# Handing a unit's two PSUM banks to VectorE and ScalarE in opposite order in the rotary stage of an attention and mixture-of-experts kernel

## The chip, the cores and the metric

One Trainium2 chip, all 8 cores, one launch. Each core computes 1024 of the 8192 tokens and runs the same program; no core waits for another in the stage that is changed. The metric is the device time of the slowest core, in microseconds.

## The reference

One transformer layer on `x` of shape (4, 2048, 2048). Attention part, on the layer-normed input:

```
q_lat  = h @ Wq_down.T + bq_down             # (.., 512)
kv_lat = h @ Wkv_down.T + bkv_down           # (.., 512)
q_half = q_lat @ Wq_up.T + bq_up             # (.., 1024)
q = concat([q_half, rotary(q_half)])         # (.., 2048), 16 heads of 128
k = the same from kv_lat with Wk_up, bk_up
v = kv_lat @ Wv_up.T + bv_up
rotary(x) = concat([x1*cos - x2*sin, x1*sin + x2*cos])   # x1, x2: halves of x
x = x + softmax(q k^T / sqrt(128)) v @ Wo.T + bo
```

A feed-forward part follows: layer norm and RMS norm, a router with the best two of 8 experts, the experts, and one shared expert.

## The kernel before, in words

Each core works out the keys and values of a whole sequence (2048 tokens) and the queries of its own 1024 tokens. The program is written out by hand: one function for each engine holds that engine's instructions in order, and semaphores are the only ties between engines. The stages are: layer norm, transposes and latents (to 173 us), **the up-projections with the rotation** (to 274 us), the rest of V (to 322 us), attention (to 596 us), the output projection and routing, the shared expert, the experts' gate and up products, the experts' down products and the mix.

The stage around the change has 24 units. Unit `u` is `b, j = divmod(u, 4)`: block `b` is 512 tokens (blocks 0 and 1 of the queries, 2 to 5 of the keys) and `j` names a pair of heads, `j` and `j + 4`, the two halves `x1` and `x2` that the rotation mixes. A unit's way:

- TensorE, `up(u)` (L1100 to L1111): eight matmuls of 128x512 into two PSUM banks, first half in bank `u % 2 * 2`, second half in the next. So two units' bank pairs are in turn, and `up(u)` waits until VectorE (`rope_rd`) and ScalarE (`sq_ready`) are through with unit `u - 2`. Behind `up(u)` stand `norms(u - 1)` (L1113 to L1120, two matmuls with one output row, which add up squared norms) and, for the first 8 units, two V chunks (L1129, L1132) that ScalarE evacuates (L692).
- ScalarE (L694 to L709): for each half `w`, in order, the unrotated head to SBUF (L702, Identity with bias) and its square (L705), which increments `sq_ready`.
- VectorE (L848 to L867): four products with `cos` and `sin`, two from each half's bank, into four buffers `rsc[u % 2]` (L863, L864 from the first half; L866, L867 from the second). The first two wait for ScalarE's first square, the last two for its second, so an engine never reads a bank while the other does. Every fourth unit, ahead of these, VectorE reduces the norms' row (L846), which waits for all eight norm matmuls of the block before.
- GpSimd, `rotated(u)` (L420 to L426): the difference and the sum of the four buffers, to the rotated heads. VectorE waits for it two units later (`rope_done`). Between units GpSimd issues DMAs that cast later weights to bf16 (L404), after units 1, 3, 5, 7, 10, 13, 16, 19 and 22.

Behind unit 23 VectorE waits for GpSimd's last result (L869), writes the ones column of V (L871), and evacuates V chunks 16 to 63 (L881) while TensorE makes them (L1129). Later the output weights `WoT` are loaded by GpSimd's queue when half of attention is done (L443), and first used at L1217.

The core of the order before, on VectorE:

```
e.wait_ge(self.sq_ready, 2 * u + 1)
...
e.scalar_tensor_tensor(rsc[0][:, :], xa, ba, c_t, ALU.add, ALU.mult)
e.scalar_tensor_tensor(rsc[1][:, :], xa, ba, s_t, ALU.add, ALU.mult)
e.wait_ge(self.sq_ready, 2 * u + 2)
```

Of the kernel before, what the change touches and what calls it, by code (L numbers as in the profile page):

```python
# [14 lines left out]
ALU = mybir.AluOpType  # L15
# [83 lines left out]
class Kernel:  # L99
# [264 lines left out]
    def gpsimd_program(self, e):  # L364
# [55 lines left out]
        def rotated(u):  # L420
            b, j = divmod(u, 4)
            out, col = (self.q_h, b * 512) if b < 2 else (self.K_h, (b - 2) * 512)
            rsc = self.rsc[u % 2]
            e.wait_ge(self.rope_rd, u + 1)
            e.tensor_sub(out[8 + j][:, col:col + 512], rsc[0][:, :], rsc[2][:, :]).then_inc(self.rope_done, 1)
            e.tensor_add(out[12 + j][:, col:col + 512], rsc[1][:, :], rsc[3][:, :]).then_inc(self.rope_done, 1)  # L426

# [3 lines left out]
        for u in range(24):  # L431
            rotated(u)
            if u in (1, 3, 5, 7, 10, 13, 16, 19, 22):
                to_bf16(n)
                n += 1
# [194 lines left out]
    def scalar_program(self, e):  # L630
# [58 lines left out]
        def v_out(v):  # L689
            grp, tc, out, b = self.v_chunk(v)  # L690
            e.wait_ge(self.v_done, v + 1)
            e.activation(out, self.bank(b).rearrange("p (h x) -> p h x", x=P), AF.Identity).then_inc(self.va_out, 1)  # L692

        for u in range(24):  # L694
            b, j = divmod(u, 4)
            out, bias, cols = (self.q_h, self.bqup, slice(b * 512, (b + 1) * 512)) if b < 2 else (
                self.K_h, self.bkup, slice((b - 2) * 512, (b - 1) * 512))
            halves = [self.bank(u % 2 * 2 + w) for w in range(2)]
            e.wait_ge(self.up_done, u + 1)
            for w in range(2):  # L700
                jj = j + 4 * w
                e.activation(out[jj][:, cols], halves[w], AF.Identity, bias=bias[:, jj:jj + 1])  # L702
                if u >= 2:
                    e.wait_ge(self.norm_done, 2 * (u - 2) + w + 1)
                e.activation(self.sq[u % 2 * 2 + w][:, :], halves[w], AF.Square,  # L705
                             bias=bias[:, jj:jj + 1]).then_inc(self.sq_ready, 1)
            if u < 8:
                v_out(2 * u)
                v_out(2 * u + 1)  # L709
# [85 lines left out]
    def vector_program(self, e):  # L795
# [48 lines left out]
        def block_max(b):  # L844
            e.wait_ge(self.norm_done, 8 * (b + 1))
            e.tensor_reduce(self.nrow[0:1, b:b + 1], self.PS[0:1, 7 * 512:8 * 512], AX.X, ALU.max).then_inc(self.max_out, 1)  # L846

        for u in range(24):  # L848
            b, j = divmod(u, 4)
            bias, col = (self.bqup, b * 512) if b < 2 else (self.bkup, (b - 2) * 512)  # L850
            w = slice(col, col + 512)
            c_t, s_t = self.cos[j % 2][:, w], self.sin[j % 2][:, w]
            xa, xb = (self.bank(u % 2 * 2 + k) for k in range(2))
            ba, bb = bias[:, j:j + 1], bias[:, j + 4:j + 5]
            if u < 2:
                e.wait_ge(self.trig_done, 1 + 2 * (u + 1))
            if j == 0 and b >= 1:
                block_max(b - 1)
            e.wait_ge(self.sq_ready, 2 * u + 1)
            if u >= 2:  # L860
                e.wait_ge(self.rope_done, 2 * (u - 1))
            rsc = self.rsc[u % 2]
            e.scalar_tensor_tensor(rsc[0][:, :], xa, ba, c_t, ALU.add, ALU.mult)  # L863
            e.scalar_tensor_tensor(rsc[1][:, :], xa, ba, s_t, ALU.add, ALU.mult)  # L864
            e.wait_ge(self.sq_ready, 2 * u + 2)
            e.scalar_tensor_tensor(rsc[2][:, :], xb, bb, s_t, ALU.add, ALU.mult)  # L866
            e.scalar_tensor_tensor(rsc[3][:, :], xb, bb, c_t, ALU.add, ALU.mult).then_inc(self.rope_rd, 1)  # L867
        block_max(5)
        e.wait_ge(self.rope_done, 48)  # L869
        for i in range(2):  # L870
# [46 lines left out]
        for tc in range(8):  # L917
# [5 lines left out]
            for nsl in range(4):  # L923
                w = slice(nsl * 512, (nsl + 1) * 512)
# [135 lines left out]
    def tensor_program(self, e):  # L1060
# [39 lines left out]
        def up(u):  # L1100
            b, j = divmod(u, 4)
            lat, W, col = (self.q_latT, self.W3, b * 512) if b < 2 else (self.kv_latT, self.W4, (b - 2) * 512)
            if u >= 2:
                e.wait_ge(self.rope_rd, u - 1)
                e.wait_ge(self.sq_ready, 2 * (u - 1))
            for w in range(2):
                jj = j + 4 * w
                for k in range(4):
                    ins = e.matmul(self.bank(u % 2 * 2 + w), W[:, k * QHW + jj * P:k * QHW + (jj + 1) * P],  # L1109
                                   lat[k][:, col:col + 512], start=(k == 0), stop=(k == 3))  # L1110
            ins.then_inc(self.up_done, 1)  # L1111
# [10 lines left out]
        def v_part(v):  # L1122
            grp, tc, out, b = self.v_chunk(v)
            last = v - 3 if v < 32 else v - 4
            if last >= 0 and v not in range(32, 36):
                eng, n = self.v_evac(last)
                e.wait_ge(self.va_out if eng == "act" else self.vd_out, n)
            for k in range(4):
                ins = e.matmul(self.bank(b), self.kv_latT[k][:, tc * P:(tc + 1) * P],  # L1129
                               self.W5[:, k * H + grp * 512:k * H + (grp + 1) * 512], start=(k == 0), stop=(k == 3 and grp > 0))  # L1130
            if grp == 0:
                ins = e.matmul(self.bank(b), self.ones_bf[0:1, :], self.bv_row[0:1, :], start=False, stop=True)  # L1132
            ins.then_inc(self.v_done, 1)
# [4 lines left out]
        for u in range(24):  # L1138
            up(u)
            if u >= 1:  # L1140
                norms(u - 1)
            if u < 8:
                v_part(2 * u)
                v_part(2 * u + 1)
        norms(23)
        for v in range(16, 32):
            v_part(v)
        e.wait_ge(self.rope_rd, 24)
        e.wait_ge(self.sq_ready, 48)
        for v in range(32, 64):  # L1150
            v_part(v)
# [333 lines left out]
```

## Time and profile before

| | us |
|---|---|
| median of 3 runs | 1536.39 |
| lowest, highest | 1534.25, 1538.68 |
| the profiled execution, its time | 1535.03 |
| its span (slowest core, first to last instruction) | 1533.2 |
| spans of the 8 cores | 1517.1 to 1533.2 |
| TensorE busy | 1359.5 |
| VectorE, ScalarE, GpSimd busy | 488.4, 600.1, 280.4 |

The profile is of one execution on its slowest core, core 0. Engines: PE is TensorE (PEld its weight loads), ACT ScalarE, DVE VectorE, POOL GpSimd, SP the sync engine. A matmul's row of 0.38 us is longer than the 0.21 us in which the next one follows, since matmuls overlap; the other engines' instructions overlap by a few hundredths too, so both the start-to-start time and the duration are needed. An arrow in brackets gives the idle time ahead of an instruction and what ended it.

### The profile page before, as it was taken

To read this page: it belongs to the slowest core of one execution; us is meant where nothing else is said; L and a number is where in the kernel's file an instruction comes from. 1 tells how busy PE (TensorE), PEld (TensorE's weight loads), DVE (VectorE), ACT (ScalarE), POOL (GpSimd) and SP (SyncE) were. 2 spreads that over 40 slices of the span, in tenths; PEclk is the share of its full clock that TensorE was granted. 3 is DMA by queue.
4 is the path that set the end of the run, shared out by engine and by line. 5 is a ranking of instruction groups with operands and counts; after the bars stand their busy time and mean duration, and the time that the engine had idled before them with its cause. 6 is when DMAs were issued, how large, how long until landed. Compare 5 with 4: busy or idle time off the path is not lost.

```text
span 1533.2 us, 29994 instructions; the slowest of 8 cores (1517.1 to 1533.2 us)
## 1 busy us (share of the span) xinstructions
PE 1359.5 (89%) x9574; PEld 806.8 (53%) x9693; DVE 488.4 (32%) x1003; ACT 600.1 (39%) x848; POOL 280.4 (18%) x313
## 2 busy tenths in 40 slices
PE   1786797899999999999899899999999989998884
PEld 1343332356666665454344597777777764443331
DVE  5575168741111112655311231111111110140415
ACT  4444577159999995333100241111111112222120
POOL 2000158200000201311050100000000004344241
PEclk9889899999999999999899999999999999999997
DMA  9999965899999999565789999999999999999998
GB/s 228 233 164 153 110 101 100 106 112 110 110 112 168 189 140 141 173 185 147 150 191 209 183 164 189 172 195 191 183 194 192 199 318 322 325 298 312 299 321 266
DMA packets 72234, 293.45 MB, mean 191 GB/s; under 512 B 12184, under 2 KB 16280, under 8 KB 49312
## 3 DMA queue, kind: packets, MB, share of 16 engines
q0 software_dynamic: 36240, 159.32, 65.2%
q1 hardware_dynamic: 31392, 118.50, 24.6%
q10 hardware_dynamic: 4464, 13.71, 2.7%
q8 instruction: 96, 1.57, 0.4%
q14 instruction: 42, 0.34, 0.1%
HBM read 377.86 MB, written 97.55 MB: 310 GB/s over the span
## 4 chain that ended last, share of the span: by engine, by line
PE 63%; DMA 16%; issue 8%; DVE 6%; ACT 4%; POOL 1%; SPq 1%; another core or an unknown queue 0%; ACTq 0%; DVEq 0%; POOLq 0%
PE PS L1332 22%; PE PS L1167 8%; PE PS L1187 7%; PE PS L1282 6%; PE PS L1217 6%; PE PS L1129 4%; DMA ring<-wgu 4%; PE PS L1080 3%; DMA eo<-eo_st,eid 3%; DMA g<-eo 3%; DMA x_in<-x_full 3%; DMA out<-bt 2%; PE PS L1109 2%; ACT A_T L720 1%; DVE stats L804 1%
## 5 line engine op out<-in xcount | busy, mean ns | idle before, releaser
L1332 PE MATMUL PS<-ring,hTs 128*128 x2944 | 370.0, 272 | 12.3 <-DMA ring<-wgu 7.3
L1332 PEld LDWEIGHTS PS<-ring,hTs 128*128 128x128 bf16 x2944 | 282.6, 97 | 90.1 <-issue 27.9
L720 ACT ACTIVATE A_T<-PS,ebias 128x1024 bf16<-128x1024 f32 x256 | 262.0, 1113 | 51.1 <-PE PS L1167 50.3
L777 ACT ACTIVATE sg<-PS 128x128 f32<-128x128 f32 x184 | 51.1, 278 | 321.5 <-PE PS L1332 321.5
L1332 PE MATMUL PS<-ring,a_sp 128*128 x628 | 157.9, 390 | 19.1 <-DMA ring<-w_bf 12.2
L1187 PEld LDWEIGHTS PS<-V,A_T 128*128 128x128 bf16 x2048 | 134.6, 97 | 62.2 <-issue 9.4
L1187 PE MATMUL PS<-V,A_T 128*128 128x129 bf16 x2048 | 159.5, 220 | 1.7 <-issue 1.3
L1037 DVE TENSOR_TENSOR at<-sg,PS 128x128 bf16<-128x128 f32 x184 | 53.0, 288 | 328.6 <-ACT sg L777 326.9
L1167 PE MATMUL PS<-q,K 128*128 128x512 bf16 x462 | 140.9, 377 | 12.6 <-issue 7.2
L519 POOL DMA_INDIRECT eo<-eo_st,eid x92 | 93.0, 1011 | 203.1 <-issue 102.8
L791 ACT ACTIVATE eo_st<-PS 128x512 f32<-128x512 f32 x92 | 54.9, 597 | 173.3 <-PE PS L1332 121.7
L1080 PE MATMUL PS<-xT,W 128*128 128x512 bf16 x373 | 95.8, 417 | 29.0 <-ACT xT L656 24.8
L1332 PEld LDWEIGHTS PS<-ring,a_sp 128*128 128x128 bf16 x644 | 64.4, 100 | 99.6 <-issue 29.3
L1217 PE MATMUL PS<-WoT,aoT 128*128 128x512 bf16 x496 | 113.1, 379 | 2.6 <-DVE aoT L906 1.8
L1282 PE MATMUL PS<-hT,ring 128*128 128x512 bf16 x501 | 111.9, 381 | 2.3 <-issue 0.9
L451 POOL DMA_DIRECT2D ring<-wgu x56 | 30.0, 540 | 360.6 <-PE PS L1332 306.2
L1282 PEld LDWEIGHTS PS<-hT,ring 128*128 128x128 bf16 x512 | 50.1, 98 | 62.9 <-issue 4.5
L1080 PEld LDWEIGHTS PS<-xT,W 128*128 128x128 bf16 x384 | 39.8, 105 | 80.2 <-issue 47.5
L896 DVE RECIPROCAL r<-PS 128x4 f32<-128x4 f32 x32 | 5.8, 182 | 228.2 <-PE PS L1187 228.2
L1217 PEld LDWEIGHTS PS<-WoT,aoT 128*128 128x128 bf16 x512 | 48.6, 98 | 55.6 <-issue 1.7
L1129 PE MATMUL PS<-W,kv_latT 128*128 128x512 bf16 x250 | 62.3, 400 | 4.6 <-DVE V L881 4.2
L1055 DVE SCALAR_TENSOR_TENSOR bt<-g,wts,bt 128x512 f32<-128x512 f32 x32 | 24.0, 750 | 115.9 <-issue 62.2
(193 smaller groups left out, 1289.9 us busy)
## 6 DMA issues: line engine op xcount, KB each, us to landing
ring<-wgu POOLq DMA_DIRECT2D x56, 1024.0 KB, 24.7
ring<-w_bf SPq DMA_DIRECT2D x44, 1024.0 KB, 16.1
w_bf<-wdn POOLq DMA_DIRECT2D x32, 1024.0 KB, 28.4
x_in<-x_full SPq DMA_DIRECT2D x16, 1024.0 KB, 10.5
g<-eo SPq DMA_DIRECT2D x56, 256.0 KB
w_bf<-wgu POOLq DMA_DIRECT2D x8, 1024.0 KB, 27.5
x_t<-x_full SPq DMA_DIRECT2D x8, 1024.0 KB, 10.5
WoT<-woT POOLq DMA_DIRECT2D x1, 8192.0 KB, 95.9
```

Source lines behind the costliest of these rows:

```text
L519: e.indirect_dma_start(out=d[f"eo{q}"][:, :], in_=self.eo_st[h % 6][:, :], out_offset=bass.IndirectOffsetOnAxis(ap=self.eid[:, s:s + 1], a ...
L720: e.activation(self.A_T[:, third], self.PS[:, half], AF.Exp, bias=self.ebias[:, 0:1], scale=SCL).then_inc(self.exp_out, 1)
L777: e.activation(self.sg[g % 2][:, :], self.bank(g % 4, P), AF.Silu).then_inc(self.silu_out, 1)
L791: e.activation(self.eo_st[h % 6][:, :], self.bank((h + 8 * (h // NSLOT)) % 8), AF.Identity).then_inc(self.eo_evac, 1)
L1037: e.tensor_mul(self.at[n % 2][:, i * P:(i + 1) * P], self.sg[g % 2][:, :], self.bank(g % 4, 2 * P)[:, P:2 * P]).then_inc(self.at_ready, 1)
L1080: ins = e.matmul(self.bank(4 + s % 4), W[:, k * LAT + mm * P:k * LAT + (mm + 1) * P], self.xT[g % 2][:, k * 512:(k + 1) * 512], start=(k = ...
L1129: ins = e.matmul(self.bank(b), self.kv_latT[k][:, tc * P:(tc + 1) * P], self.W5[:, k * H + grp * 512:k * H + (grp + 1) * 512], start=(k == ...
L1167: ins = e.matmul(self.bank(g % 2 * 2 + i), self.K_h[h][:, kc * P:(kc + 1) * P], self.q_h[h][:, qt * 512:(qt + 1) * 512], start=True, stop= ...
L1187: ins = e.matmul(self.PS[:, o0:o0 + 129], self.A_T[:, a0:a0 + P], V[:, v0:v0 + 129], start=False, stop=(kc == 15 and qc % 2 == 1))
L1217: ins = e.matmul(self.bank(nsl), self.aoT[tc % 2][:, k * P:(k + 1) * P], self.WoT[:, k * H + nsl * 512:k * H + (nsl + 1) * 512], start=(k ...
L1282: ins = e.matmul(self.bank(f % 2 * 4 + c0 // 64 + half), self.ring[:, SG[f] * CHUNK + k * 256 + c0:SG[f] * CHUNK + k * 256 + c0 + P], self ...
L1332: ins = e.matmul(out, stat, self.ring_bytes[:, bass.ds(at + first, 2 * width)].bitcast(BF16), **flags)
```

## The change

VectorE starts a unit with the second half's bank as soon as TensorE has filled the pair (`up_done`), while ScalarE has the first half's bank. Then they change over: VectorE waits for ScalarE's first square, and ScalarE waits, new, until VectorE has read the second half's bank. `rope_rd` is now incremented twice per unit, once for each half, so the three waits on it elsewhere are rescaled. Computation, tiles and DMAs stay the same.

```
--- before.py
+++ after.py
@@ -421,7 +421,7 @@
             b, j = divmod(u, 4)
             out, col = (self.q_h, b * 512) if b < 2 else (self.K_h, (b - 2) * 512)
             rsc = self.rsc[u % 2]
-            e.wait_ge(self.rope_rd, u + 1)
+            e.wait_ge(self.rope_rd, 2 * u + 2)
             e.tensor_sub(out[8 + j][:, col:col + 512], rsc[0][:, :], rsc[2][:, :]).then_inc(self.rope_done, 1)
             e.tensor_add(out[12 + j][:, col:col + 512], rsc[1][:, :], rsc[3][:, :]).then_inc(self.rope_done, 1)
 
@@ -699,6 +699,8 @@
             e.wait_ge(self.up_done, u + 1)
             for w in range(2):
                 jj = j + 4 * w
+                if w == 1:
+                    e.wait_ge(self.rope_rd, 2 * u + 1)
                 e.activation(out[jj][:, cols], halves[w], AF.Identity, bias=bias[:, jj:jj + 1])
                 if u >= 2:
                     e.wait_ge(self.norm_done, 2 * (u - 2) + w + 1)
@@ -856,15 +858,15 @@
                 e.wait_ge(self.trig_done, 1 + 2 * (u + 1))
             if j == 0 and b >= 1:
                 block_max(b - 1)
-            e.wait_ge(self.sq_ready, 2 * u + 1)
+            e.wait_ge(self.up_done, u + 1)
             if u >= 2:
                 e.wait_ge(self.rope_done, 2 * (u - 1))
             rsc = self.rsc[u % 2]
-            e.scalar_tensor_tensor(rsc[0][:, :], xa, ba, c_t, ALU.add, ALU.mult)
-            e.scalar_tensor_tensor(rsc[1][:, :], xa, ba, s_t, ALU.add, ALU.mult)
-            e.wait_ge(self.sq_ready, 2 * u + 2)
             e.scalar_tensor_tensor(rsc[2][:, :], xb, bb, s_t, ALU.add, ALU.mult)
             e.scalar_tensor_tensor(rsc[3][:, :], xb, bb, c_t, ALU.add, ALU.mult).then_inc(self.rope_rd, 1)
+            e.wait_ge(self.sq_ready, 2 * u + 1)
+            e.scalar_tensor_tensor(rsc[0][:, :], xa, ba, c_t, ALU.add, ALU.mult)
+            e.scalar_tensor_tensor(rsc[1][:, :], xa, ba, s_t, ALU.add, ALU.mult).then_inc(self.rope_rd, 1)
         block_max(5)
         e.wait_ge(self.rope_done, 48)
         for i in range(2):
@@ -1101,7 +1103,7 @@
             b, j = divmod(u, 4)
             lat, W, col = (self.q_latT, self.W3, b * 512) if b < 2 else (self.kv_latT, self.W4, (b - 2) * 512)
             if u >= 2:
-                e.wait_ge(self.rope_rd, u - 1)
+                e.wait_ge(self.rope_rd, 2 * (u - 1))
                 e.wait_ge(self.sq_ready, 2 * (u - 1))
             for w in range(2):
                 jj = j + 4 * w
@@ -1145,7 +1147,7 @@
         norms(23)
         for v in range(16, 32):
             v_part(v)
-        e.wait_ge(self.rope_rd, 24)
+        e.wait_ge(self.rope_rd, 48)
         e.wait_ge(self.sq_ready, 48)
         for v in range(32, 64):
             v_part(v)
```

## Rows read from the trace of the kernel before

**Rows 1.** The page, busy time, share of the span and instructions of each engine.
```profile
PE 1359.5 (89%) x9574; PEld 806.8 (53%) x9693; DVE 488.4 (32%) x1003; ACT 600.1 (39%) x848; POOL 280.4 (18%) x313
```

**Rows 2.** Stretches: length, busy PE, PEld, DVE, ACT, POOL, clock, DMA share, GB/s.
```profile
193.00:222.30 29.30, 29.14 (x117) 9.52 (x120) 17.04 (x25) 20.85 (x36) 14.95 (x15) 1.00 0.67 108
222.30:274.20 51.90, 38.42 (x157) 13.24 (x159) 45.48 (x68) 38.70 (x64) 41.75 (x37) 1.00 0.57 102
274.20:280.00 5.80, 1.58 (x8) 0.51 (x7) 2.34 (x9) 0.77 (x1) 4.08 (x6) 0.90 0.67 62
280.00:322.50 42.50, 41.90 (x178) 18.50 (x182) 32.19 (x48) 0.92 (x3) 1.55 (x3) 0.93 1.00 111
```

**Rows 3.** Order of time, units 3 and 4: start, length, instruction, idle before.
```profile
195.68 1.90 PE L1109 MATMUL PS<-q_latT,W 128*128 128x512 bf16 x8
...
197.68 0.69 ACT L702 ACTIVATE q<-PS,bqup_sb 128x512 bf16<-128x512 f32 x1 [1.23 <-PE PS L1109]
...
200.61 1.90 PE L1109 MATMUL PS<-q_latT,W 128*128 128x512 bf16 x8
200.78 0.61 ACT L692 ACTIVATE V<-PS 128x512 bf16<-128x512 f32 x1 [0.19 <-PE PS L1132]
```

**Rows 4.** Order of time, the reduce ahead of unit 8 and its first product.
```profile
222.86 0.68 DVE L846 TENSOR_REDUCE nrow<-PS 1x1 f32<-1x512 f32 x1 [1.30 <-PE PS L1119]
...
223.77 0.75 DVE L863 SCALAR_TENSOR_TENSOR rsc<-PS,bkup_sb,cos 128x512 f32<-128x512 f32 x1 [0.23 <-ACT sqt L705]
```

**Rows 5.** Order of time, end of unit 10 to the start of unit 12.
```profile
231.49 0.74 DVE L866 SCALAR_TENSOR_TENSOR rsc<-PS,bkup_sb,sin 128x512 f32<-128x512 f32 x1
...
232.15 0.74 DVE L867 SCALAR_TENSOR_TENSOR rsc<-PS,bkup_sb,cos 128x512 f32<-128x512 f32 x1
...
233.03 1.28 POOL L425 TENSOR_TENSOR K<-rsc,rsc 128x512 bf16<-128x512 f32 x1 [1.26 <-DVE rsc L867]
...
233.14 1.89 PE L1109 MATMUL PS<-kv_latT,W 128*128 128x512 bf16 x7 [1.36 <-DVE rsc L867]
...
234.27 1.27 POOL L426 TENSOR_TENSOR K<-rsc,rsc 128x512 bf16<-128x512 f32 x1
...
235.13 0.69 ACT L702 ACTIVATE K<-PS,bkup_sb 128x512 bf16<-128x512 f32 x1 [1.34 <-PE PS L1109]
235.48 0.54 POOL L404 DMA_DIRECT2D w_bf<-wdn  x1
235.66 0.68 DVE L846 TENSOR_REDUCE nrow<-PS 1x1 f32<-1x512 f32 x1
235.71 0.68 ACT L705 ACTIVATE sqt<-PS,bkup_sb 128x512 bf16<-128x512 f32 x1
...
236.56 0.75 DVE L863 SCALAR_TENSOR_TENSOR rsc<-PS,bkup_sb,cos 128x512 f32<-128x512 f32 x1 [0.23 <-ACT sqt L705]
```

**Rows 6.** Order of time, starts of units 16 and 20, the end behind unit 23.
```profile
249.72 0.75 DVE L863 SCALAR_TENSOR_TENSOR rsc<-PS,bkup_sb,cos 128x512 f32<-128x512 f32 x1 [0.58 <-ACT sqt L705]
...
262.54 0.75 DVE L863 SCALAR_TENSOR_TENSOR rsc<-PS,bkup_sb,cos 128x512 f32<-128x512 f32 x1 [0.23 <-ACT sqt L705]
...
273.56 0.74 DVE L867 SCALAR_TENSOR_TENSOR rsc<-PS,bkup_sb,cos 128x512 f32<-128x512 f32 x1
...
276.04 1.26 POOL L426 TENSOR_TENSOR K<-rsc,rsc 128x512 bf16<-128x512 f32 x1
...
277.89 0.17 DVE L871 MEMSET V<- 128x128 bf16 x1 [3.00 <-POOL K L426]
...
280.02 20.21 PE L1129 MATMUL PS<-W,kv_latT 128*128 128x512 bf16 x78 [4.24 <-DVE V L881]
```

**Rows 7.** The load of WoT: issue, time to landing, first use of it.
```profile
462.28 1.18 POOL L443 DMA_DIRECT2D WoT<-woT  x1
...
WoT<-woT POOLq DMA_DIRECT2D x1, 8192.0 KB, 95.9
...
597.49 3.40 PE PS L1217 x15
```

More of the change, by code:

```diff
@@ L423, in rotated @@
             rsc = self.rsc[u % 2]
-            e.wait_ge(self.rope_rd, u + 1)
+            e.wait_ge(self.rope_rd, 2 * u + 2)
             e.tensor_sub(out[8 + j][:, col:col + 512], rsc[0][:, :], rsc[2][:, :]).then_inc(self.rope_done, 1)
@@ L701, in scalar_program @@
                 jj = j + 4 * w
+                if w == 1:
+                    e.wait_ge(self.rope_rd, 2 * u + 1)
                 e.activation(out[jj][:, cols], halves[w], AF.Identity, bias=bias[:, jj:jj + 1])
@@ L858, in vector_program @@
                 block_max(b - 1)
-            e.wait_ge(self.sq_ready, 2 * u + 1)
+            e.wait_ge(self.up_done, u + 1)
             if u >= 2:
@@ L862, in vector_program @@
             rsc = self.rsc[u % 2]
-            e.scalar_tensor_tensor(rsc[0][:, :], xa, ba, c_t, ALU.add, ALU.mult)
-            e.scalar_tensor_tensor(rsc[1][:, :], xa, ba, s_t, ALU.add, ALU.mult)
-            e.wait_ge(self.sq_ready, 2 * u + 2)
             e.scalar_tensor_tensor(rsc[2][:, :], xb, bb, s_t, ALU.add, ALU.mult)
             e.scalar_tensor_tensor(rsc[3][:, :], xb, bb, c_t, ALU.add, ALU.mult).then_inc(self.rope_rd, 1)
+            e.wait_ge(self.sq_ready, 2 * u + 1)
+            e.scalar_tensor_tensor(rsc[0][:, :], xa, ba, c_t, ALU.add, ALU.mult)
+            e.scalar_tensor_tensor(rsc[1][:, :], xa, ba, s_t, ALU.add, ALU.mult).then_inc(self.rope_rd, 1)
         block_max(5)
@@ L1103, in up @@
             if u >= 2:
-                e.wait_ge(self.rope_rd, u - 1)
+                e.wait_ge(self.rope_rd, 2 * (u - 1))
                 e.wait_ge(self.sq_ready, 2 * (u - 1))
@@ L1147, in tensor_program @@
             v_part(v)
-        e.wait_ge(self.rope_rd, 24)
+        e.wait_ge(self.rope_rd, 48)
         e.wait_ge(self.sq_ready, 48)
```

## The prediction

> **What bounds the kernel now.** I read the page first, for the engines' shares, then busy time and granted clock in stretches around the rotation, then the order of time there, unit by unit. On the page TensorE is busy 89% of the span [rows 1], so VectorE, at 32%, can matter only where TensorE waits for it. The stretch table shows where. While units 0 to 7 are made (193 to 222.3 us) TensorE works 29.14 of 29.3 us. While units 8 to 23 are made (222.3 to 274.2) it works 38.42 of 51.9 us and VectorE 45.48. In the 5.8 us behind that TensorE works 1.58 us [rows 2]. Only the last two stretches, 58 us of 1533, have something to give.
>
> Units 0 to 7: one unit follows the other after 4.93 us (195.68 to 200.61), TensorE has two V chunks beside each unit, and ScalarE has its last V bank only 0.19 us after it is filled [rows 3]. TensorE sets the pace. Units 8 to 23: VectorE begins a unit (L863) at 223.77 for unit 8 and at 236.56 for unit 12, so four units take 12.79 us; unit 16 begins at 249.72, unit 20 at 262.54: 12.82 us. The four between take 13.16 us, of which 0.36 is a stall that I do not explain and leave on both sides [rows 4 to 6]. A pair of units is 6.40 us, 3.20 a unit, while four instructions at 0.66 us start to start are 2.64 [rows 5]. The difference is VectorE waiting for ScalarE: TensorE restarts on a bank pair when VectorE is through with it (L867 at 232.15, L1109 at 233.14), ScalarE starts at 235.13, VectorE 1.43 us behind it at 236.56 [rows 5].
>
> **The change, part by part.** No arithmetic, no tile and no DMA changes; the same 96 VectorE and 96 ScalarE instructions run. What moves is who has which bank first, and what is waited for.
>
> *Gain.* VectorE no longer stands behind ScalarE's two instructions at the head of a unit: 1.43 us of the bank round trip goes. That trip was 0.99 (L867 to L1109) + 1.99 (to ScalarE) + 1.43 + 1.98 (VectorE's first to last instruction) = 6.39 us a pair, which is the 6.40 measured. Without the 1.43 it is 4.96, under VectorE's own 5.28 for two units, so this ring stops binding. What is late next are three others.
>
> *VectorE itself*: 2.64 us a unit.
>
> *ScalarE ring, the added wait (L705's half two behind VectorE's half two).* VectorE's second instruction starts 0.66 into the unit and lasts 0.74; from its end to ScalarE's start I take 0.20 (VectorE to GpSimd takes 0.14, to TensorE 0.25 [rows 5]; bounds 0.14 and 0.25). ScalarE then does half two and the next unit's half one: 0.58 + 0.57 + 0.57 + 0.70 from start to end, 0.17 to VectorE (235.71 + 0.68 to 236.56), which has 1.32 us of work left. Sum: 5.50 us for two units, 2.75 a unit. Queued behind the wait on ScalarE are, up to unit 7, the two V evacuations; see below.
>
> *GpSimd ring.* It exists in both kernels (the rsc buffers are two deep) but lies idle before: VectorE last instruction to GpSimd 0.88, its two instructions 1.24 apart, the second 1.27 long [rows 5]. From GpSimd's end back to VectorE no row shows it alone. Low bound 0.17, the ScalarE-to-VectorE value; high bound 0.59, the only place where VectorE stands still for GpSimd (276.04 + 1.26 = 277.30, memset at 277.89 [rows 6]). I take 0.38, the middle: a memset's row is not an arithmetic instruction's. Two units then take at least 1.98 + 0.88 + 1.24 + 1.27 + 0.38 = 5.75 us, with bounds 5.54 and 5.96.
> By the Trainium skill, GPSIMD Engine Reference, section 2.1 Instruction dispatch, a GpSimd instruction counts as complete, and its semaphore moves, only when its writes have landed for all eight cores. By that the 0.59 is the value to take and the sum below would be 0.6 us smaller in gain; the tail row agrees with it, no row of the rotation shows it.
>
> *The block maximum.* Every fourth unit VectorE first reduces the row of squared norms (L846), and that needs ScalarE's second half of the unit before. Before the change this is free: VectorE would wait for ScalarE anyway, and the reduce (235.66) sits in that wait. Now ScalarE's second half is later and VectorE earlier. From the start of unit u-1: 0.66 + 0.74 + 0.20 + 0.58 + 0.68 (ScalarE) + 0.17 + 0.38 (one norm matmul) + 0.11 + 0.66 (the reduce) = 4.18 us to the start of unit u, in place of 2.64. The cover is gone and the price of each is about 1.5 us against the floor.
>
> *GpSimd's cast issues*, 0.54 us each (235.48 [rows 5]), after units 10, 13, 16, 19: hidden before in GpSimd's idle time, now partly in its ring. Bounds 0 and 0.54 each; I take 0.15, as the ring has slack after each long step. Together +0.6.
>
> *Sum.* Four units are one long step 4.18, then 2.64, then 5.75 - 2.64 = 3.11, then 2.64: 12.57 us against 12.80. Three such groups (8 to 20) give 0.7. The last group has no reduce in front of its end: start of unit 20 to the last instruction of unit 23 is 2.64 + 3.11 + 2.64 + 1.98 = 10.37 against 11.02 (262.54 to 273.56 [rows 6]): 0.65. Unit 8 starts straight behind its reduce, 222.86 + 0.66 = 223.52, not at 223.77 [rows 4]: 0.25. Minus the 0.6 of the issues: **1.0 us gained**. With the ends: 0.17 and no issue cost gives 2.4 gained; 0.59 and 0.54 each gives 1.4 lost.
>
> *Units 0 to 7: nothing.* VectorE can free the second bank at 197.68 + 0.66 + 0.74 + 0.20 = 199.28, ScalarE, which starts at 197.68, took it 0.58 + 0.57 us later, at 198.83; it slips 0.45 us. At unit 4, behind a reduce, about 1.6. Its last V bank fills only at 200.6, and no TensorE instruction waits for one of these within the unit; without TensorE's 4.93 us this would cost the 0.45 a unit.
>
> *The tail.* TensorE waits until 280.02 for the first V evacuation, which stands behind GpSimd's last unit; that path starts at VectorE's last instruction and is unchanged (273.56 to 280.02, 6.46 us). So the gain passes to V and attention. Attention is bound by TensorE and ScalarE, and the next large load, WoT, is issued at 462.28, when half of attention is done, takes 95.9 us and is wanted at 597.49 [rows 7]: 39 us of cover. Passed on in full.
>
> The sum is made against the profiled execution (1535.03 us, span 1533.2), 1.4 us under the median of the three runs, 1536.39; the difference goes against the median: 1536.4 - 1.0 = 1535.4.
>
> **The rivals.**
> *A, the floor is reached.* GpSimd's reply, ScalarE's ring and the reduce all hide, and VectorE never stops: 0.25 earlier, 16 x 2.64 + 3 x 0.66 = 44.2 us in place of 50.45 (223.77 to 274.22): 6.5 us gained, 1529.9. For it: VectorE's 88% busy share there, and that the change removes its named wait. Against it: the reduce needs a result that now comes later.
> *B, GpSimd sets the pace, slower than before.* In the place where rsc buffers are handed back, with the 0.59 us reply and every cast issue fully exposed (+2.2): 1.4 us lost, 1537.8. It decides from a reply of some 0.45 us with issues exposed.
> *C, the clock.* TensorE idles 4.24 us ahead of 280.02 [rows 6] and is granted 0.93 over the next 42.5 us [rows 2], which is 3.0 us. Denser work in the rotation and a shorter idle could keep the clock: up to 3 us more, 1532.9 for most of it. Against: the idle shortens by well under 1 us.
> *D, no effect.* The microsecond is taken back later by a DMA queue that runs at its own pace (the cores' DMA engines are busy all of the stretch behind 280 [rows 2] with GpSimd's casts): 1536.4.
>
> **How the numbers follow.** My forecast 0.68, A 0.07, B 0.08, C 0.07, D 0.10. About 0.3%, 4.6 us, is what a measurement of this kernel can tell from no change. The forecast with its bounds (1534.0 to 1537.8), B, C and D lie inside; only A is outside, and the runs of before spread over 4.4 us by themselves. Faster 0.09, same 0.85, slower 0.06. The range takes the bounds, B, C and half the spread of the runs at each side: 1531.0 to 1540.0.
>
> **What would show it.** Right: VectorE's instructions on the second bank within 0.2 us of the reduce or of TensorE's end; steps of about 2.6, 3.1, 2.6 and 4.2 us; four units in 12.4 to 12.9; idle time of VectorE released by GpSimd (none before) and by TensorE's norm matmul ahead of L846; first V evacuation about 1 us earlier. The steps ahead of unit 8 unchanged at 4.93. Wrong: four units under 11.8 us (the reduce hides, rival A) or over 13.2 (rival B); a granted clock near 1.00 behind the rotation (C); V evacuation earlier but attention's end not (D).

## The result and the profile after

The changed kernel takes 1531.94 us at the median (22 runs, lowest 1523.9); the kernel before takes 1538.47 us on the same chip. The ratio is 0.9962, with an interval from 0.9944 to 0.9979: 5.8 us faster, 3.2 to 8.6. I had forecast 1.0. The ratio leaves out the executions in which some cores ran at a lower clock throughout, and the medians don't, so the medians differ by more (6.5 us). A second comparison, on another chip, gave 0.9968 (0.9937 to 0.9999). The profiled execution took 1528.05 us, on core 5 with a span of 1526.3.

The page has nearly the same totals for ScalarE and VectorE as before, and TensorE at 90% in place of 89%.

```profile
PE 1371.5 (90%) x9693; PEld 806.8 (53%) x9693; DVE 488.4 (32%) x1003; ACT 599.9 (39%) x848; POOL 282.0 (18%) x313
```

The page's TensorE row is 12 us above [rows 1], but it holds 119 more matmul records of the same program. Records were missing before; the busy totals can't be compared.

The stretches that answer to [rows 2], of core 5 (length, busy time of PE, PEld, DVE, ACT, POOL, granted clock, DMA share, GB/s):

```profile
190.00:219.00 29.00, 29.00 (x119) 9.37 (x119) 15.91 (x25) 20.63 (x36) 16.21 (x15) 1.00 0.88 105
219.30:266.20 46.90, 37.55 (x149) 12.60 (x147) 44.47 (x67) 36.92 (x62) 38.64 (x34) 1.00 0.75 108
266.20:272.00 5.80, 4.76 (x13) 1.60 (x13) 2.53 (x9) 1.00 (x3) 4.71 (x6) 0.71 0.95 100
272.00:286.00 14.00, 13.35 (x62) 6.06 (x63) 11.54 (x18) 1.55 (x3) 0.52 (x1) 1.00 0.99 108
286.00:312.00 26.00, 25.97 (x121) 11.76 (x119) 20.95 (x32) 0.00 (x0) 1.03 (x2) 1.00 1.00 108
```

In units 0 to 7 TensorE is busy throughout, as before, and one unit's matmuls still follow the last one's after 4.93 us. VectorE's starts there no longer follow at that pace: the steps into units 4 to 8 are 5.99, 3.87, 4.93, 4.93 and 5.99 us, as units 4 and 8 stand behind their reduce. Units 8 to 23, from unit 8's first product to the last, take 46.95 us (219.34 to 266.29) where they took 49.79 (223.77 to 273.56). VectorE is now busy 44.47 of 46.90 us. The clock column also differs on this core: the stretch below full clock now lies in the wait (0.71), and the V chunks behind it run at 1.00, where they had 0.93 [rows 2].

Units 8 to 10 in order of time, from the reduce ahead of unit 8. The columns are start, length, engine, line, instruction, and in brackets the idle time ahead with what ended it. L865 and L866 are the second half's products and come first now; L868 and L869 are the first half's.

```profile
218.74 0.68 DVE L848 TENSOR_REDUCE nrow<-PS 1x1 f32<-1x512 f32 x1 [2.66 <-PE PS L1121]
...
219.34 0.73 DVE L865 SCALAR_TENSOR_TENSOR rsc<-PS,bkup_sb,sin 128x512 f32<-128x512 f32 x1
...
221.98 0.73 DVE L865 SCALAR_TENSOR_TENSOR rsc<-PS,bkup_sb,sin 128x512 f32<-128x512 f32 x1
...
222.20 1.27 POOL L425 TENSOR_TENSOR K<-rsc,rsc 128x512 bf16<-128x512 f32 x1 [3.00 <-DVE rsc L869]
...
223.44 1.26 POOL L426 TENSOR_TENSOR K<-rsc,rsc 128x512 bf16<-128x512 f32 x1
223.46 0.69 ACT L704 ACTIVATE K<-PS,bkup_sb 128x512 bf16<-128x512 f32 x1 [0.21 <-DVE rsc L866]
...
224.80 0.75 DVE L865 SCALAR_TENSOR_TENSOR rsc<-PS,bkup_sb,sin 128x512 f32<-128x512 f32 x1
...
227.52 0.75 DVE L865 SCALAR_TENSOR_TENSOR rsc<-PS,bkup_sb,sin 128x512 f32<-128x512 f32 x1
```

The reader is to see the steps: 219.34, 221.98, 224.80, 227.52 are 2.64, 2.82 and 2.72 us apart. The first step is VectorE's own time. The second ends 0.10 us after GpSimd's second instruction (223.44 + 1.26 = 224.70): that is GpSimd's ring. In the third ScalarE waits, new, for VectorE (L704 at 223.46).

The long step, at the reduce ahead of unit 16, and the one unit that a cast issue delays:

```profile
248.98 0.54 POOL L404 DMA_DIRECT2D w_bf<-wdn  x1
...
250.77 1.26 POOL L426 TENSOR_TENSOR K<-rsc,rsc 128x512 bf16<-128x512 f32 x1
...
252.13 0.75 DVE L865 SCALAR_TENSOR_TENSOR rsc<-PS,bkup_sb,sin 128x512 f32<-128x512 f32 x1 [0.27 <-POOL K L426]
...
255.05 0.38 PE L1121 MATMUL PS<-sqt,onec_bf 128*1 128x512 bf16 x1 [0.48 <-ACT sqt L707]
...
255.53 0.68 DVE L848 TENSOR_REDUCE nrow<-PS 1x1 f32<-1x512 f32 x1 [0.67 <-PE PS L1121]
...
256.14 0.73 DVE L865 SCALAR_TENSOR_TENSOR rsc<-PS,bkup_sb,sin 128x512 f32<-128x512 f32 x1
...
257.62 0.69 ACT L704 ACTIVATE K<-PS,bkup_sb 128x512 bf16<-128x512 f32 x1 [1.56 <-DVE rsc L866]
```

The step into this unit is 4.01 us (252.13 to 256.14); VectorE waits for TensorE's norm matmul, as forecast. The step ahead is 2.99, because GpSimd issued a cast (L404) between its units. Groups of four units take 12.18, 12.17 and 12.45 us where they took 12.79, 13.16 and 12.82; from unit 20 to the last product 10.15 us pass in place of 11.02.

The end of the rotation, which answers to [rows 6]:

```profile
266.29 0.74 DVE L869 SCALAR_TENSOR_TENSOR rsc<-PS,bkup_sb,sin 128x512 f32<-128x512 f32 x1
...
267.52 4.45 PE L1131 MATMUL PS<-W,kv_latT 128*128 128x512 bf16 x12
...
268.67 1.26 POOL L426 TENSOR_TENSOR K<-rsc,rsc 128x512 bf16<-128x512 f32 x1
...
270.53 0.17 DVE L873 MEMSET V<- 128x128 bf16 x1 [2.16 <-POOL K L426]
...
272.65 11.60 PE L1131 MATMUL PS<-W,kv_latT 128*128 128x512 bf16 x53 [0.68 <-DVE V L883]
```

From VectorE's last product to TensorE behind its wait, 6.36 us pass (6.46 before). TensorE's idle time shrank from 4.24 to 0.68 us, for two reasons. The twelve V matmuls ahead of it take 4.45 us on this core, where in the kernel before, on core 0, they took 2.76. And they start later: 1.23 us behind VectorE's last product, where they started 0.54 us ahead of it. On four other cores of the same profile (0, 3, 4, 6) the twelve take 2.76 us and 2.36 us of idle time are left. The kernel before, core 0, then the changed kernel, core 0, whose last product starts at 266.98:

```profile
273.02 2.76 PE L1129 MATMUL PS<-W,kv_latT 128*128 128x512 bf16 x12
```

```profile
268.21 2.76 PE L1131 MATMUL PS<-W,kv_latT 128*128 128x512 bf16 x12
273.34 3.90 PE L1131 MATMUL PS<-W,kv_latT 128*128 128x512 bf16 x10 [2.36 <-DVE V L883]
```

**Where the time went, on all eight cores.** I took three marks in each core's trace: unit 8's first product, the ones-column memset behind the rotation, and the first score matmul of attention. Means of the eight cores, us:

| | before | after | difference |
|---|---|---|---|
| first up-projection matmul to unit 8 | 48.97 | 48.81 | -0.16 |
| unit 8 to the memset | 54.14 | 51.20 | -2.94 |
| memset to the start of the last V matmul | 43.11 | 41.56 | -1.55 |
| first up-projection to first score matmul | 147.76 | 143.10 | -4.66 |
| first score matmul to the end | 1208.5 | 1205.4 | -3.1 |

The second row is the rotation. It is the same on every core: 54.1 to 54.3 before, 51.2 after. The third row is not: after, it is 40.75 on four cores and 42.3 to 42.4 on the other four (before: 42.4 or 43.5). The last row holds four fifths of the program and nothing of the change; between two profiled executions of the changed kernel, on two chips, it differs by 11.0 us, so it can't tell whether 3 us of it are an effect.

### The profile page after: what moved, and what is told of

The parts are those of the page before. It is cut to its first block, busy times and chain, and to the rows that moved or that the text cites. A ratio compares the mean times of both kernels' runs of the same rounds, so it can differ in the third digit from the quotient of the medians.

```text
span 1526.3 us, 30137 instructions; the slowest of 8 cores (1508.8 to 1526.3 us)
## 1 busy us (share of the span) xinstructions
PE 1371.5 (90%) x9693; PEld 806.8 (53%) x9693; DVE 488.4 (32%) x1003; ACT 599.9 (39%) x848; POOL 282.0 (18%) x313
## 4 chain that ended last, share of the span: by engine, by line
PE 65%; DMA 19%; DVE 5%; issue 4%; ACT 4%; POOL 1%; SPq 1%; another core or an unknown queue 0%; DVEq 0%; ACTq 0%; POOLq 0%
PE PS L1334 24%; PE PS L1169 8%; PE PS L1189 7%; PE PS L1219 7%; DMA g<-eo 7%; PE PS L1284 6%; DMA out<-bt 5%; PE PS L1131 4%; PE PS L1082 3%; DMA x_in<-x_full 3%; DMA eo<-eo_st,eid 2%; DMA ring<-wgu 2%; ACT A_T L722 1%; PE PS L1345 1%; DVE stats L806 1%
## 5 line engine op out<-in xcount | busy, mean ns | idle before, releaser
L1169 PE MATMUL PS<-q,K 128*128 128x512 bf16 x512 | 151.7, 377 | 5.3 <-ACT A_T L722 1.8
L1219 PE MATMUL PS<-WoT,aoT 128*128 128x512 bf16 x512 | 116.4, 382 | 1.6 <-DVE aoT L908 1.6
```

What stands on the lines that cost most here:

```text
L1169: ins = e.matmul(self.bank(g % 2 * 2 + i), self.K_h[h][:, kc * P:(kc + 1) * P], self.q_h[h][:, qt * 512:(qt + 1) * 512], start=True, stop= ...
L1219: ins = e.matmul(self.bank(nsl), self.aoT[tc % 2][:, k * P:(k + 1) * P], self.WoT[:, k * H + nsl * 512:k * H + (nsl + 1) * 512], start=(k ...
```

## The experiments

A ring, here and below, is a closed chain of waits in which buffers or banks are handed round and come back. Theory 1: the rotation is paced in turn by VectorE's 2.64 us, GpSimd's ring and the chain through the norms to the reduce, as forecast, with a short reply of GpSimd. Theory 2: it is paced by something else (ScalarE throughout, or TensorE), and the gain has another cause. Beside these stood what the V stage's 1.5 us are. "Changed" means the kernel after the change. Kernels with a ratio were compared with the kernel before in several rounds; the others ran once.

### The reduce behind the second half's products

```
-            if j == 0 and b >= 1:
-                block_max(b - 1)
             e.wait_ge(self.up_done, u + 1)
...
             e.scalar_tensor_tensor(rsc[3][:, :], xb, bb, c_t, ALU.add, ALU.mult).then_inc(self.rope_rd, 1)
+            if j == 0 and b >= 1:
+                block_max(b - 1)
             e.wait_ge(self.sq_ready, 2 * u + 1)
```

> The changed kernel with the reduce of the squared norms moved behind a unit's second-half products on VectorE. Theory 1 (what is left in the rotation is a ring of waits, and the long step of 4.00 us at every fourth unit is VectorE waiting for ScalarE's last square and TensorE's norm matmul): the two steps around the reduce fall from 4.00 + 2.64 to about 5.9 us, so 0.7 us is gained at units 12, 16 and 20 and a few tenths at 8; from the first up-projection to the ones column of V, mean of the cores, about 97.8 us in place of 100.0, total about 2 us less than the changed kernel (ratio to the kernel before about 0.995). Rival (VectorE's four products set the pace and the reduce only adds its own 0.6 us wherever it stands): four units stay at 12.2 us, 100.0 stays, total as the changed kernel.

Measured, unit 12 of core 0 in order of time, with the next unit's start (L863 and L864 are the second half's products here):

```profile
231.51 0.74 DVE L864 SCALAR_TENSOR_TENSOR rsc<-PS,bkup_sb,cos 128x512 f32<-128x512 f32 x1
232.17 0.67 DVE L848 TENSOR_REDUCE nrow<-PS 1x1 f32<-1x512 f32 x1
232.77 0.73 DVE L868 SCALAR_TENSOR_TENSOR rsc<-PS,bkup_sb,cos 128x512 f32<-128x512 f32 x1
233.43 0.73 DVE L869 SCALAR_TENSOR_TENSOR rsc<-PS,bkup_sb,sin 128x512 f32<-128x512 f32 x1
234.09 0.73 DVE L863 SCALAR_TENSOR_TENSOR rsc<-PS,bkup_sb,sin 128x512 f32<-128x512 f32 x1
```

The reduce stands between products with no idle time ahead of it. The steps of a group are 3.24, 2.83, 2.64 and 2.83, groups take 11.54 to 11.70 us, and from the first up-projection to the memset 97.77 us pass (100.00 in the changed kernel): 2.2 us less, as theory 1 has it. Of these 1.27 lie behind unit 8's first product and 0.97 ahead of it, where the step into unit 8 is 4.93 us and no longer 5.99; a few tenths were expected there. The long step is the chain through the norms. The whole kernel took 1536.9 against 1544.22 us, ratio 0.9961 (0.9921 to 1.0002). The changed kernel has 0.9962, but this interval is 12 us wide and can't tell whether the 2.2 us reach the total.

### GpSimd's difference in four pieces, in the changed kernel and in the kernel before

```
-            e.tensor_sub(out[8 + j][:, col:col + 512], rsc[0][:, :], rsc[2][:, :]).then_inc(self.rope_done, 1)
+            for c in range(0, 512, 128):
+                ins = e.tensor_sub(out[8 + j][:, col + c:col + c + 128], rsc[0][:, c:c + 128], rsc[2][:, c:c + 128])
+            ins.then_inc(self.rope_done, 1)
```

In the changed kernel:

> The changed kernel with GpSimd's difference cut into four instructions of 128 columns, which makes GpSimd's part of a unit longer by x (some 0.4 to 0.6 us) and changes nothing else. Theory 1 (with the change the ring through GpSimd and the two rsc buffers has no slack left, 5.46 us for two units of which VectorE uses 5.28): each group of four units grows by about x, the last one and the tail too, so first up-projection to the ones column of V grows by 4 to 5 times x, about 102 to 103 us. Rival (ScalarE's ring or VectorE itself binds, GpSimd has slack as before the change): only the tail grows, by x, about 100.5 us.

In the kernel before:

> The kernel before with the same cut of GpSimd's difference into four instructions, 0.42 us more in each unit as the run on the changed kernel measured. Theory 1 (before the change GpSimd's ring has slack, 5.46 us of 6.40 for a pair, and GpSimd is busy 2.46 of 3.20 us a unit): the four-unit groups stay at 12.8, only the tail grows by 0.4; first up-projection to the ones column 103.5 to 104 us in place of 103.1. Rival (a longer GpSimd costs the same anywhere): 106 us, as the 3.2 us that the changed kernel lost.

The pieces cost x = 0.42 us a unit, seen in the changed kernel's order of time (core 0; first piece at 231.23, sum at 232.89, 1.66 us instead of 1.24):

```profile
229.89 1.26 POOL L428 TENSOR_TENSOR K<-rsc,rsc 128x512 bf16<-128x512 f32 x1
...
231.23 1.70 POOL L426 TENSOR_TENSOR K<-rsc,rsc 128x128 bf16<-128x128 f32 x4
231.25 0.75 DVE L867 SCALAR_TENSOR_TENSOR rsc<-PS,bkup_sb,sin 128x512 f32<-128x512 f32 x1 [0.16 <-POOL K L428]
...
232.89 1.27 POOL L428 TENSOR_TENSOR K<-rsc,rsc 128x512 bf16<-128x512 f32 x1
```

VectorE stands still for GpSimd, and unit 8 to the memset takes 54.49 us instead of 51.20: +3.3, more than the expectation's 4 to 5 times x, about 2, since GpSimd's own 2.9 us a unit now also exceeds VectorE's. In the kernel before the groups stay at 12.80, 13.15 and 12.83 us; the same stretch takes 54.97 instead of 54.14, +0.8, of which the last group has 0.2 and the path behind it 0.6. GpSimd's time is free in the groups before the change and sets the pace after it. That is theory 1.

### ScalarE's second-half copy in two pieces

```
-                e.activation(out[jj][:, cols], halves[w], AF.Identity, bias=bias[:, jj:jj + 1])
+                if w == 0:
+                    e.activation(out[jj][:, cols], halves[w], AF.Identity, bias=bias[:, jj:jj + 1])
+                else:
+                    for c in range(0, 512, 256):
+                        e.activation(out[jj][:, cols.start + c:cols.start + c + 256], halves[w][:, c:c + 256],
+                                     AF.Identity, bias=bias[:, jj:jj + 1])
```

> The changed kernel with ScalarE's copy of the second half in two instructions of 256 columns, some 0.2 to 0.3 us more (y) behind the wait that the change added. Theory 1 (the ring through that wait stands at 5.50 us a pair, as tight as GpSimd's 5.46, and the long step hangs on the same instructions): the long step grows by y, pairs by about y; each four-unit group by 1.5 to 2 times y, some 0.4 to 0.5; to the ones column 101.3 to 102.5 us. Rival (the added wait is slack, GpSimd alone binds): only the long steps grow, 4 times y, 100.8 or so.

The pieces cost 0.16 us (core 6: L708 at 231.06, L712 at 231.79, 0.73 apart instead of 0.57):

```profile
231.06 0.84 ACT L708 ACTIVATE K<-PS,bkup_sb 128x256 bf16<-128x256 f32 x2 [0.30 <-DVE rsc L871]
...
231.79 0.69 ACT L712 ACTIVATE sqt<-PS,bkup_sb 128x512 bf16<-128x512 f32 x1
...
232.38 0.75 DVE L870 SCALAR_TENSOR_TENSOR rsc<-PS,bkup_sb,sin 128x512 f32<-128x512 f32 x1
```

The first two groups grow by 0.30 us, under twice the 0.16, the third, where the cast issue's delay hides part of it, by 0.15, and unit 8 to the memset by 0.77 us, nearly 5 times. Were ScalarE the pace of every unit, a group would grow by four times the cost, 0.64; were its added wait slack, only the long step would grow, by 0.16. It sets the pace in the long step (4.15) and in one more (2.84 instead of 2.72).

### The cast issues moved behind the rotation

```
-            if u in (1, 3, 5, 7, 10, 13, 16, 19, 22):
+            if u in (1, 3, 5, 7, 9):
...
-        for i in range(17, 22):
+        for i in range(13, 22):
             to_bf16(i)
```

> The changed kernel with the four cast issues after units 13, 16, 19 and 22 moved behind unit 23 on GpSimd, the one after unit 10 to unit 9. Theory 1 (cast issues of 0.54 us fit into GpSimd's slack except behind unit 16): step 18 to 19 goes from 2.99 to 2.72 us, and the last unit's rotation starts 0.27 us earlier; first up-projection to the ones column about 99.5 us in place of 100.0. Rival (each issue was exposed, 0.54 each, as in the lower bound of the prediction): 98.0 us. Behind it the casts end later by up to four issues; if they reach the load of WoT attention's end moves, otherwise not.

Unit 18 to 19 takes 2.72 us instead of 2.99, the tail 0.26 less, and unit 8 to the memset 50.64 instead of 51.20: -0.56. The cast issues cost one unit and the tail a quarter of a microsecond each and nothing elsewhere. From the first up-projection the mean is 100.17 us and not the 99.5 expected; the excess lies ahead of unit 8 (49.53 us, 50.9 on two cores), where this edit changes nothing. The one execution took 1549.89 us with two cores at a mean granted clock of 0.95, so no effect on the total is read from it.

### The change for units 8 to 23 alone

```
-                if w == 1:
+                if w == 1 and u >= 8:
                     e.wait_ge(self.rope_rd, 2 * u + 1)
...
-            e.wait_ge(self.up_done, u + 1)
+            e.wait_ge(*((self.up_done, u + 1) if u >= 8 else (self.sq_ready, 2 * u + 1)))
```

Units 0 to 7 keep the old order of the four products.

> The change for units 8 to 23 alone; units 0 to 7 keep the order of before. Theory 1 (units 0 to 7 are paced by TensorE and gain nothing): the same as the changed kernel: groups of 12.2 us, first up-projection to the ones column 100.0 us (mean of the cores, within 0.4). Rival (part of the gain is made in units 0 to 7, by an earlier start of the chain): 101 or more.

Unit 8 to the memset takes 51.21 us against 51.20 with the whole change: the gain of that stretch is all made by units 8 to 23. The part ahead of unit 8 can't be read as closely. It runs from 48.4 to 49.7 us by core before, from 48.1 to 49.6 changed and from 49.4 to 50.6 here, with a granted clock that differs by core in its first 20 us. So from the first up-projection to the memset this kernel takes 100.78 us, outside the 0.4 us around 100.0 that I expected and just short of the rival's 101; the traces don't say how much of the excess is the clock.

### TensorE kept busy in its wait, in both kernels

```
         for v in range(16, 32):
+            if v == 19:
+                e.wait_ge(self.rope_rd, 23)
+                for k in range(16):
+                    e.matmul(self.bank(0), self.kv_latT[k % 4][:, 0:P], self.W5[:, k % 4 * H:k % 4 * H + 512],
+                             start=(k == 0), stop=(k == 16 - 1))
             v_part(v)
```

This is the kernel before; the changed kernel gets 8 such matmuls, behind a wait for `rope_rd` at 46. Nothing reads what they write.

> The kernel before, with 16 extra matmuls of 128x512 (3.4 us at the full clock) into a free bank where TensorE waits for the first V evacuation; nothing reads them. Theory 2 (1.5 us of the gain is the clock: TensorE runs slowly for some us behind the idle stretch, and with the change that slow stretch falls into the wait): with the wait filled the slow stretch is over, or partly over, before the V chunks that count, and ones column of V to last V matmul falls from 43.1 us (mean of the cores) to 41.6 or less. Rival (the V stage got shorter through something else that the change moved): stays at 43.1. First up-projection to the ones column unchanged, 103.1 us, under both.

> The changed kernel with 8 extra matmuls of 128x512 (1.7 us at the full clock) at the same place, ahead of TensorE's wait for the first V evacuation; nothing reads them. Theory 2 (the clock's slow stretch, not the V work, makes the difference): ones column of V to last V matmul goes from 41.6 us (mean; the cores stand at 40.8 and 42.4) to about 40.8 on all or nearly all cores, and so to within 0.7 us of the filled kernel before (41.4). Rival (the changed kernel's V stage is shorter by something of its own): the 1.5 us between the two kernels stay. First up-projection to the ones column unchanged at 100.0.

In the kernel before, filled (core 3, TensorE in order of time):

```profile
268.90 2.76 PE L1129 MATMUL PS<-W,kv_latT 128*128 128x512 bf16 x12
271.50 3.62 PE L1150 MATMUL PS<-W,kv_latT 128*128 128x512 bf16 x16
275.74 16.56 PE L1129 MATMUL PS<-W,kv_latT 128*128 128x512 bf16 x76 [0.62 <-DVE V L881]
```

The V matmuls behind the wait follow each other 0.22 us apart (16.56 for 76); unfilled they took 20.21 for 78 [rows 6]. The memset to the last V matmul takes 41.38 us in place of 43.11, and the rotation is untouched (54.21). The changed kernel, filled, takes 41.29. On none of the sixteen cores does the clock fall in the 14 us behind the fillers; on six cores of the first kernel and five of the second it had fallen ahead of them, and there V stands at 41.5 to 41.7. So V costs the same in both kernels once TensorE doesn't idle: the 1.5 us between them are the clock, and not V's own work. I had expected 40.8 on nearly all cores of the changed kernel; it came on three.

The length of the idle time does not settle it by itself. In the changed kernel with GpSimd's difference in four pieces, core 5 idles for 3.04 us ahead of V, more than the 2.36 us above, and the matmuls behind it keep their 0.22 us:

```profile
273.83 16.35 PE L1133 MATMUL PS<-W,kv_latT 128*128 128x512 bf16 x75 [3.04 <-DVE V L885]
```

### The changed kernel once more

No edit; five rounds on the chip of the next two kernels.

> The changed kernel itself, for its time beside the others of this call and for a second profile. From all theories: ratio to the kernel before 0.996 (0.994 to 0.998); start of unit 8 to the ones column of V 51.2 us on every core, against 54.2 before; ones column of V to last V matmul 40.8 or 42.4 by core, by where the slow stretch of the clock falls (theory 2), and not one value on all.

1546.78 against 1550.94 us, ratio 0.9968 (0.9937 to 0.9999). Unit 8 to the memset is 51.20 again. The V stage takes 40.75 us on all eight cores, where I expected the two values of the first profile. So V's part of the gain, against 43.11, is 0.7 us on some cores of the first profile and 2.4 on the others and here, by where a core's clock is low. The kernel before has one profile only, so how much its own 43.11 varies isn't known.

### More of the same kind: all in one, and V's evacuation alone

The first kernel is the changed one with the reduce behind the second half's products, the casts behind the rotation, and V chunks 16 to 19 evacuated ahead of the wait for GpSimd's last unit:

```
         block_max(5)
+        e.wait_ge(self.w_in["up"], 16 * 5)
...
+        e.wait_ge(self.rope_done, 46)
+        for v in range(16, 20):
+            v_out(v)
         e.wait_ge(self.rope_done, 48)
...
-        for v in range(16, 64):
+        for v in range(20, 64):
```

> The changed kernel with the reduce behind the second-half products, the four late casts behind unit 23, and V chunks 16 to 19 evacuated ahead of the wait for GpSimd's last unit. Theory 1: what is left is the rings, the reduce, and TensorE's wait for the first V evacuation; with all three shortened, first up-projection to first score matmul is 138.5 to 139.5 us in place of 143.1 (147.8 before), ratio to the kernel before 0.994. Rival (what is gained in this stage is given back, since attention and the later loads run at the pace of DMAs already issued): the stage is as short, the ratio stays at 0.996 or above.

The second is the kernel before with this last edit alone.

> The kernel before, with its rotation untouched and V chunks 16 to 19 evacuated ahead of the wait for GpSimd's last unit. Theory 1 and 2: TensorE's 4.24 us wait goes, but the V chunks then run into the clock's slow stretch, some 2.7 us, that the wait would have partly covered or delayed; first up-projection to first score matmul 143.5 to 145 us in place of 147.8. Rival (the wait is TensorE's only loss there and the clock stays high once it does not stand still): 142.5 or less.

First up-projection to first score matmul, on that chip: 141.59 us in the changed kernel, 139.53 with all edits, 142.53 in the kernel before with V evacuated early, whose rotation is the old one. The total ratios to the kernel before are 0.9968 (0.9937 to 0.9999), 0.9972 (0.9956 to 0.9988) and 0.9977 (0.9957 to 0.9997). Against 147.76 in the kernel before (profiled on the first chip) the stage gives 6.2, 8.2 and 5.2 us; the totals give 5.0, 4.3 and 3.6. The ratio of 0.994 that I expected of all edits together is outside its interval, which stands for 1.9 to 6.8 us and leaves the stage's 8.2 out. If the stage of the kernel before is as long on this chip, which no run shows, the reading "given back" holds for this kernel. It isn't shown for the other two: their intervals, 0.2 to 9.8 and 0.5 to 6.7 us, hold the 6.2 and the 5.2. Nor do they tell the kernel with all edits from the changed one. My guess of 143.5 to 145 us for early evacuation alone missed too: it took 142.53.

Part of what is given back may show in the clock. The kernel with the reduce behind, core 0, stretches around its first score matmul at 311.5:

```profile
291.50:311.50 20.00, 19.18 (x90) 8.61 (x89) 15.99 (x24) 0.00 (x0) 1.03 (x2) 1.00 1.01 111
311.50:321.50 10.00, 9.05 (x56) 5.18 (x56) 0.00 (x0) 6.52 (x7) 0.90 (x2) 0.66 1.00 113
321.50:331.50 10.00, 9.87 (x98) 6.22 (x96) 1.31 (x5) 9.80 (x11) 0.56 (x2) 1.00 1.01 108
```

The first 10 us of attention have a clock of 0.66. Four of the eight cores show such a stretch (0.66 or 0.83) in this kernel and five in the one with all edits, but none in the kernel before and none in either profile of the changed kernel. Attention takes 275.05 and 275.72 us there (274.22 before; 273.88 and 274.32 changed), 1.2 and 1.4 us more. Against this being the answer: the stretch isn't tied to a shorter stage. The kernel before with GpSimd's pieces, whose stage is 0.7 us longer, has it on three cores, four more variants have it on one to three, and attention takes from 273.45 to 275.10 us in the other variants. In the first of the two kernels the four cores with the longest attention have this stretch; in the second the cores without it are no faster. So where the rest of the stage's gain goes stays open.

## Why the prediction was right or wrong

The time fell inside the range, and the order of what would pace the rotation was right. The size was not: 1.0 us forecast, 5.8 measured, with an interval that leaves 1.0 out. That it fell inside the range owes something to luck: the range was set around 1536.4 us, and the kernel before came out at 1538.47 in the comparison; 5.8 us under 1536.4 would have been just below the range's 1531.0. Nor did "within 0.3%", which had the highest chance, come out: 0.38% is just past it, and the interval (0.21 to 0.56%) spans it.

**What held.** VectorE no longer stands behind ScalarE: 2.64 us for the first step of a group, now as forecast. Then GpSimd's ring, ScalarE's ring and the reduce take turns. ScalarE's ring was forecast at 5.50 us for two units; steps two and three make 5.54 (2.82 + 2.72). Units 0 to 7 give nothing: TensorE's pace there is still 4.93 us, and undoing the change in them moved nothing behind unit 8. (The sign "steps ahead of unit 8 unchanged" holds for TensorE only; VectorE's are 5.99 and 3.87 us around unit 4.) The path behind the last product is 6.36 us against 6.46. The gain passes on to attention, whose first matmul comes 4.66 us earlier.

**GpSimd's reply: a term mis-sized, 0.10 us, not 0.38.** It lies below my lower bound of 0.17. VectorE starts 0.10 us after GpSimd's end at 224.80 and at 252.13. The upper bound, 0.59, was taken from the memset [rows 6]; this row misled, since the same memset again stands 0.60 us behind GpSimd after the change (268.67 + 1.26 = 269.93, memset at 270.53) while the products follow at 0.10. A ring of two units is 1.98 + 0.88 + 1.24 + 1.26 + 0.10 = 5.46 us, not 5.75. I had set beside it that, by the Trainium skill (GPSIMD Engine Reference, section 2.1 Instruction dispatch), the semaphore moves only when all eight cores' writes have landed, and that the 0.59 was then the value to take. (With four replies in its sum the 0.59 takes 0.84 us from the gain, not the 0.6 written there.) The products at 0.10 us show that the landing costs no such time, or that it lies within the instruction's row; the measurement decides, and rival B, which stood on it, is ruled out.

**The long step: 4.00 us, not 4.18**, and **the cast issues: 0.27 us once, not 0.15 four times.** The removal of the casts gave the second directly (-0.56, the tail's share included). The slack behind each long step hides the others.

**The stall "left on both sides".** The step into unit 16 was 0.36 us longer than its peers before [rows 6]; the changed kernel has 4.01 there, like its other long steps. Leaving an unexplained stall on both sides was a choice without a reason. Why it goes I can't say.

Together: the three groups are 0.61, 0.99 and 0.37 us shorter, 1.97 where I had 0.7. Three replies (2.82 instead of 3.11 us for the step) bring 0.87 of the missing 1.27, three long steps 0.54 and the stall 0.36; three fourth steps (2.72, ScalarE's, not 2.64) take 0.24 and the one cast issue 0.27. The last group gives 0.87 (0.65 forecast), the start of unit 8 0.16 on the mean of the cores (0.25), the path behind the last product 0.1, and the 0.6 that I took off for the issues falls away. That is 3.1 us, which is what the first two rows of the table measure.

**Rival C, the clock, was not a rival but an addition.** I gave it 0.07 because the idle "shortens by well under 1 us". That step was wrong: where the matmuls ahead ran at full clock on both sides, it went from 4.24 to 2.36 us. I had followed the path from VectorE's last product to the first V evacuation, which is unchanged, and not what TensorE does meanwhile. Its last norm matmul needs ScalarE's last square, which now stands behind VectorE's second-half products, so the twelve V matmuls that fill the wait start 1.8 us later against VectorE's last product. What decided V's time, though, was where the slow stretch falls. Before, on core 0, TensorE idled through 4.24 us, and the granted clock was 0.50 (1.2 GHz) from within the wait until 285.7 (columns as above):

```profile
278.90:285.70 6.80, 5.68 (x14) 2.05 (x15) 3.72 (x7) 1.69 (x3) 0.00 (x0) 0.50 0.91 106
285.70:294.00 8.30, 8.25 (x39) 3.72 (x38) 6.50 (x10) 0.00 (x0) 0.52 (x1) 1.00 1.04 112
```

After, on four cores of the first profile and all of the second, the low clock falls on matmuls in front of a wait that would have passed anyway (12 in 4.45 us, idle 0.68), and the chunks behind have 1.00. On the other four it still falls in V. Before, it reached V on all eight, on three of them for a second time, behind twelve matmuls of 4.45 us. V costs 1.5 us less on the mean of the first profile, up to 2.4 on a core. The fillers show that it is the wait's idle time that brings the low clock into V before the change. What makes it fall earlier on some cores and not on others, and why 3.04 us of idle time could pass without it, stays open.

2.9 us of rotation, 1.55 of V and the start's 0.16 are 4.66 of the 5.8 in the first profile; with the second profile's V stage and start they would be 6.2. The interval of the total, 3.2 to 8.6, holds both. Rival A's 6.5 us was not reached: the reduce and the rings don't hide. Rival D did not hold for the change itself. For the further savings of the same stage, 2.1 to 3.0 us, something of its kind may: the kernel with all edits gains less in the total than in the stage, but no comparison is fine enough to show what became of the further 2 to 3 us alone.

## What to carry to other kernels

When a stage is paced by several engines that hand buffers round, write down every ring with its replies, and take a reply from a row of the same kind of instruction; one odd row (a memset here) can put both the value and the bound wrong. Test a ring by making one instruction of it longer: if the stage doesn't move, the ring has slack. When an order of waits changes, follow each engine that comes after it, not only the path that ends last: here TensorE's idle time fell by 1.9 us though that path stayed. A saving of a few microseconds ahead of a stage bound by TensorE may move a stretch of low clock to where it costs nothing; judge it by the total, in enough runs, and not by the stage.

## What was unexpected of the hardware

- A product of VectorE starts 0.10 us after the end of the GpSimd instruction that it waits for; a memset behind the same wait starts at 0.60.
- GpSimd's 128x512 instruction in four pieces of 128x128 costs 0.42 us more, ScalarE's in two pieces 0.16: some 0.14 and 0.16 us for each further instruction.
- Behind 4.24 us of idle TensorE, matmuls that else follow 0.22 us apart came 0.43 apart for 5.7 us, at a granted clock of 0.50; with the idle time filled, they kept 0.22. On one core of a variant they kept 0.22 behind 3.04 us of idle time too.
- Of two profiles of the same changed kernel one has V at 42.4 us on four cores and the other at 40.75 on all eight: a stage's difference of 1.5 us can't be read from one core.
